# Macaron transformer block with FP4 feed-forward, eight cores: another layout and order of the first loads

### What does this kernel compute?

```python
def fp4_quant_dequant(x):            # blocks of 16 along the last dimension
    xb = x.reshape(shape[:-1] + (shape[-1] // 16, 16))
    scale = jnp.maximum(jnp.max(jnp.abs(xb), axis=-1, keepdims=True) / 6.0, 1e-12)
    xn = xb / scale
    idx = jnp.searchsorted(_MID, jnp.abs(xn))
    return (_GRID[idx] * jnp.sign(xn) * scale).reshape(shape)
def fp4_linear(x, w):
    return jnp.einsum('bsk,nk->bsn', fp4_quant_dequant(x), fp4_quant_dequant(w))
def ffn(x, w_gate, w_up, w_down):    # w_gate, w_up [352, 128], w_down [128, 352]
    h = silu(fp4_linear(x, w_gate)) * fp4_linear(x, w_up)
    return fp4_linear(h, w_down)
x = x + 0.5 * ffn(layernorm(x), w_gate, w_up, w_down)
x = x + attention(layernorm(x), w_qkv, w_o)   # 16 heads of 8, 4 key groups, L2 norm of q and k, rope, causal
x = x + 0.5 * ffn(layernorm(x), w_gate, w_up, w_down)   # x: [8, 512, 128], float32
```

### What was edited?

w_gate and w_up are loaded by one transfer each, as three chunks of 118 rows that start at rows 0, 117 and 234, one chunk row of 512 bytes to each partition and chunk; neighbouring chunks share one row, which is quantised twice. TensorE's three transposes write their 118 columns 117 apart, so the shared column is written twice with the same values, the rows come out in order, and `evac_w` reads and writes 352 columns in a row. Tile 0 of x is now the first transfer of ScalarE's queue, ahead of w_up; w_qkv and the rope tables follow there. Tiles 1 to 3 of x are three transfers on SyncE's queue behind w_gate, each with a semaphore of its own, and w_down and w_o follow. GpSimd's `rope_sin` waits for the tables as well.

```diff
--- before.py
+++ after.py
...
-    WP = -(-FF // FC)
+    STEP_ROWS = FF // FC
+    WP = FF - (FC - 1) * STEP_ROWS
...
-        l_x0, l_xrest, l_rope, l_wqkv, l_wo, l_gate, l_up, l_down, stored = (sem(n) for n in (
-            "x0_loaded", "xrest_loaded", "rope_loaded", "wqkv_loaded", "wo_loaded", "wgate_loaded", "wup_loaded",
+        l_rope, l_wqkv, l_wo, l_gate, l_up, l_down, stored = (sem(n) for n in (
+            "rope_loaded", "wqkv_loaded", "wo_loaded", "wgate_loaded", "wup_loaded",
...
+        l_x = [sem(f"x{t}_loaded") for t in range(NT)]
...
-        last_rows = lambda buf, n: cols(buf, n, FP)[WP - 1:WP].rearrange("p (c k) -> p c k", c=FC)
-        last_row = lambda w: w[FF - 1:FF, :].unsqueeze(1).to_broadcast([1, FC, P])
-
-        by_chunk = lambda ap, n: ap if n == 2 else ap.rearrange("k (c p) -> k p c", p=P)[:, 0:WP, :]
-        by_row = lambda ap, n: ap if n == 2 else ap[:, 0:FC * WP].rearrange("k (p c) -> k p c", c=FC)
+        three_rows = lambda w: bass.AP(w.tensor, w.offset, [[P, WP], [STEP_ROWS * P, FC], [1, P]])
+        rows_of = lambda buf, n: cols(buf, n, FP)[0:WP].rearrange("p (c k) -> p c k", c=FC)
+
+        w_cols = (FF, FF, FP)
...
         @block.sync
         def _(sp):
-            whole = FC * (WP - 1)
...
-            sp.dma_start(wraw[0:WP - 1, 0:FP], w_gate[0:whole, :].rearrange("(p c) k -> p (c k)", c=FC)).then_inc(l_gate, 16)
-            sp.dma_start(last_rows(wraw, 0), last_row(w_gate)).then_inc(l_gate, 16)
-            sp.dma_start(xd[:, 1:NT, :], xv[:, 1:NT, :]).then_inc(l_xrest, 16)
+            sp.dma_start(rows_of(wraw, 0), three_rows(w_gate)).then_inc(l_gate, 16)
+            for t in range(1, NT):
+                sp.dma_start(xd[:, t, :], xv[:, t, :]).then_inc(l_x[t], 16)
...
-            sp.dma_start(wqkv_sb[:, :], w_qkv).then_inc(l_wqkv, 16)
-            sp.dma_start(rope_sb[:, :], rope).then_inc(l_rope, 16)
...
             def rope_sin(t):
...
+                if t == 0:
+                    pool.wait_ge(l_rope, 16)
...
         @block.scalar
         def _(act):
             def load_weights():
-                whole = FC * (WP - 1)
-                act.dma_start(last_rows(wraw, 1), last_row(w_up)).then_inc(l_up, 16)
-                act.dma_start(x[:, 0:D], x_in[0:P, :]).then_inc(l_x0, 16)
-                act.dma_start(wraw[0:WP - 1, FP:2 * FP],
-                              w_up[0:whole, :].rearrange("(p c) k -> p (c k)", c=FC)).then_inc(l_up, 16)
+                act.dma_start(x[:, 0:D], x_in[0:P, :]).then_inc(l_x[0], 16)
+                act.dma_start(rows_of(wraw, 1), three_rows(w_up)).then_inc(l_up, 16)
+                act.dma_start(wqkv_sb[:, :], w_qkv).then_inc(l_wqkv, 16)
+                act.dma_start(rope_sb[:, :], rope).then_inc(l_rope, 16)
...
              def evac_w(n):
...
-                act.activation(by_row(cols(wT, n, FP), n), by_chunk(bank(W_BANK[n], FP), n), ACT.Copy,
+                act.activation(cols(wT, n, FP)[:, 0:w_cols[n]], bank(W_BANK[n], w_cols[n]), ACT.Copy,
...
              def block_max(q, n, *emptied):
...
-                    dve.wait_ge((l_gate, l_up, l_down)[n], (32, 32, 16)[n])
+                    dve.wait_ge((l_gate, l_up, l_down)[n], 16)
...
             def transpose_w(n, *emptied):
-                rows = (WP, WP, P)[n]
+                rows, step = ((WP, STEP_ROWS), (WP, STEP_ROWS), (P, P))[n]
...
-                    ins = pe.transpose(bank(W_BANK[n])[:, c * P:c * P + rows], cols(wq, n * FC + c, P)[0:rows],
+
+                    ins = pe.transpose(bank(W_BANK[n])[:, c * step:c * step + rows], cols(wq, n * FC + c, P)[0:rows],
...
             def transpose_x0(t, *emptied):
-                if t < 2:
-                    pe.wait_ge((l_x0, l_xrest)[t], 16)
+                pe.wait_ge(l_x[t], 16)
```

### What did one profiled run look like?

One profiled execution on the slowest core, in us unless ns is written; L12 is line 12 of the kernel. 1 busy time (PEld: TensorE's weight loads), 2 busy tenths in 40 slices (PEclk: granted clock), 3 DMA queues, 4 the chain that ended last, 5 costly groups with the idle time before them and its releaser, 6 DMA issues.

```text
span 75.8 us, 1426 instructions; the slowest of 8 cores (74.1 to 75.8 us)
## 1 busy us (share of the span) xinstructions
PE 65.2 (86%) x401; PEld 41.6 (55%) x401; DVE 55.8 (74%) x220; ACT 52.4 (69%) x131; POOL 43.2 (57%) x93
## 2 busy tenths in 40 slices
PE   0906997899899899879997999999999998599970
PEld 0905986555467669335453273256223576499960
DVE  0330799989999999999867457576437999999820
ACT  0341467854683899999999997999799347566330
POOL 5540279888749966649488950493244047674700
PEclk9999999999999999999999999999999999999999
DMA  0497100000000000000000000000000000000021
GB/s 5 114 172 202 36 0 0 0 0 0 4 4 0 13 0 0 0 0 0 0 0 0 0 0 0 13 0 0 0 0 0 0 9 0 0 0 0 29 75 35
DMA packets 1975, 1.35 MB, mean 18 GB/s; under 512 B 320, under 2 KB 1968, under 8 KB 1968
## 3 DMA queue, kind: packets, MB, share of 16 engines
q1 hardware_dynamic: 1688, 1.02, 5.4%
q10 hardware_dynamic: 280, 0.25, 1.8%
HBM read 1.00 MB, written 0.26 MB: 17 GB/s over the span
## 4 chain that ended last, share of the span: by engine, by line
PE 47%; DVE 17%; issue 15%; POOL 14%; ACT 3%; POOLq 0%; DVEq 0%
PE psum L936 13%; PE psum L924 6%; PE psum L878 5%; PE psum L841 4%; POOL wq L329 3%; PE psum L850 3%; PE psum L832 3%; POOL rstd L336 3%; POOL xq L329 2%; PE psum L944 2%; DVE psum L548 2%; DVE h L626 2%; POOL wa L323 2%; PE psum L818 2%; PE psum L824 1%
## 5 line engine op out<-in xcount | busy, mean ns | idle before, releaser
L507 ACT ACTIVATE probs<-psum 128x1024 f32<-128x1024 f32 x20 | 19.4, 1031 | 0.6 <-PE psum L924 0.6
L778 PE MATMUL psum<-ident 128*128 128x128 f32 x46 | 9.5, 346 | 1.9 <-POOL ident L309 1.9
L336 POOL TENSOR_TENSOR rstd<-vareps,half 128x1 f32<-128x1 f32 x8 | 4.4, 549 | 11.3 <-ACT square L464 11.3
L936 PE MATMUL psum<-probs,v_sb 128*32 128x512 f32 x80 | 10.2, 601 | 0.5 <-DVE o_tok L726 0.4
L778 PEld LDWEIGHTS psum<-ident 128*128 128x128 f32 x46 | 8.4, 256 | 2.4 <-POOL ident L309 1.9
L323 POOL TENSOR_TENSOR ha<-h,hinv 128x352 f32<-128x352 f32 (+2 forms) x10 | 6.6, 667 | 4.7 <-DVE hinv L558 4.5
L391 POOL TENSOR_SCALAR_AFFINE_SELECT probs<-probs 128x1024 f32<-128x1024 f32 x6 | 6.5, 1092 | 1.4 <-ACT probs L507 1.4
L832 PE MATMUL psum<-wT,xT 128*128 128x352 f32 (+2 forms) x20 | 6.8, 430 | 0.5 <-ACT xT L432 0.4
L924 PE MATMUL psum<-qT,kT 32*128 32x512 f32 x40 | 6.5, 493 | 0.7 <-DVE kT L585 0.7
L474 ACT ACTIVATE sg<-psum 128x352 f32<-128x352 f32 (+2 forms) x10 | 3.9, 402 | 3.9 <-PE psum L832 3.9
L329 POOL TENSOR_TENSOR hq<-ht,hscale 128x352 f32<-128x352 f32 (+2 forms) x8 | 5.0, 636 | 2.2 <-DVE ht L574 2.2
(11 more groups left out here) (130 smaller groups left out, 165.7 us busy)
## 6 DMA issues: line engine op xcount, KB each, us to landing
out<-x_out SPq DMA_DIRECT2D x4, 64.0 KB, 1.6
x<-x_in SPq DMA_DIRECT2D x1, 192.0 KB, 4.4
wraw<-in_L_ffn_w_down SPq DMA_DIRECT2D x1, 176.0 KB, 5.6
wraw<-in_L_ffn_w_gate SPq DMA_DIRECT2D x1, 175.5 KB
wraw<-in_L_ffn_w_up ACTq DMA_DIRECT2D x1, 175.5 KB
wqkv_sb<-in_L_attn_w_qkv SPq DMA_DIRECT2D x1, 96.0 KB, 5.3
x<-x_in ACTq DMA_DIRECT2D x1, 64.0 KB, 4.2
wo_sb<-in_L_attn_w_o SPq DMA_DIRECT2D x1, 64.0 KB, 4.8
```

The lines of the kernel that those rows point to most:

```text
L336: pool.tensor_tensor(rstd[:, u:u + 1], vareps[:, u:u + 1], half[:, 0:1], ALU.pow).then_inc(s_rstd.of(u), 1)
L507: act.activation(probs[:, at:at + PAIR * J * P], psum[:, first:first + PAIR * 512], ACT.Exp, scale=ATT_SCALE).then_inc(s_exp.of(n), 1)
L778: pe.matmul(bank(place, P), ident[:, :], ident[:, :], start=True, stop=True)
L936: ins = pe.matmul(bank(PV_BANK[t])[g * ROWS:(g + 1) * ROWS, :], cols(v_sb, kt * G + g, ROWS), group_probs(m, g), start=m == FIRST_STEP[t], ...
```

### How long did it take before?

| | before |
|---|---|
| median time of 3 runs, us | 77.09 (76.52 to 77.64) |
| time of the profiled execution, us | 77.48 |
| span of its slowest core (core 6), us | 75.8 |
| spans of the 8 cores, us | 74.1 to 75.8 |
| granted TensorE clock, mean | 1.000 |
| busy: PE, DVE, ACT, POOL, us | 65.2, 55.8, 52.4, 43.2 |
| HBM read by the core, MB | 1.00 |

### What did the forecast say?

The prediction took the start to be bound by the wait for tile 0 of x, followed by a dependent chain to the end: 77.09 - 1.1 = 76.0 us, with a range of 74.9 to 77.2 us.

### Did it help?

Run time went up by 8.6%.

The changed kernel takes 83.70 us (median of 4 runs, 83.50 to 83.76) against 77.03 us before. The ratio is 1.086, with a 95% interval of 1.078 to 1.094: 6.7 us slower, where 76.0 us was forecast. Ratios compare the executions within 1.5% of the fastest of their kernel, as a few take longer at a lower granted clock.

The account below looks back on a forecast made before the run.

Parts of the forecast that it names:

- At the start the kernel waits above all for tile 0 of x: Kernel start: w_gate is there at 3.33 us, but TensorE stands until tile 0 of x lands at 6.37 us.
- x can land up to 1.34 us sooner: ScalarE's queue: x issued at 0.81 instead of 2.15 us lands by 5.03 us; about 1.1 us taken after a 0.2 us deduction.
- w_gate may land an us later: Weight loads in 354 pieces of 512 bytes: w_gate lands at about 4.4 us, still ahead of x.
- w_up is read later than it lands: Load of w_up: not read before 8.70 us, or about 7.6 us with the shift, which should be after its landing.
- The chain is dependent work to the end, so nearly all of it should arrive there: From tile 0 to the kernel's end: nearly all of the 1.1 us arrives, 77.09 to 76.0 us.
- The way to the other side: Smaller pieces fill the transfer engines; w_up, tile 1 or w_down lands about 1.6 us late: 78.7 us; slower by over 2%: 0.07.

### Why was the prediction wrong?

The main cause of the 6.7 us is the number of partitions in the two weight loads. Loads of 118 partitions are carried by 2 of the 16 transfer engines, those of 117 before by 13. On the slowest core w_gate was read at 10.12 us instead of 3.33 and w_up at 14.81 us instead of 8.70, and the 6.1 us at w_up are as much as the growth of the span (75.8 to 81.8 us). Two runs show it from both sides. Issuing the same 512-byte pieces as 112 and 6 partitions brought the changed kernel to 75.2 us, ratio 0.975 (0.970 to 0.980). Issuing the old 1,536-byte pieces as 106 partitions (2 engines) and 11, with equal packets in all, delayed w_up to 12.18 us in the old kernel, which took 83.85 us in its one run. That this time is so near to the changed kernel's is luck: its cores end at 79.5 to 79.7 us where TensorE's first product of the feed-forward took 0.86 us, and at 81.1 to 82.1 us where it took 1.54 us.

So of the 6.1 us at w_up, 3.5 us came with two engines and the old pieces. The other 2.6 us fit the pieces of 512 bytes on those two engines (40 GB/s where the larger ones had 50, an estimate). Over many engines the small pieces cost nothing that shows.

Step by step:

- **"At the start the kernel waits above all for tile 0 of x": right for the slowest core, but it was not the only wait near.** In the old kernel with tile 0 issued first, it was read at 4.01 us instead of 6.37, and the time did not change (0.992 to 1.003 of before): w_up at 7.78 us and tile 1 took over the wait. In the old kernel's slowest core w_up was read at 8.70 us without a wait, and the prediction took that for slack; the row shows only when VectorE was ready. Three other cores of the same trace did wait for w_up, until 7.56 to 8.06 us, so there was hardly any slack for a shift of 1.1 us.
- **"x can land up to 1.34 us sooner", 1.1 us taken: mis-sized, both ways.** In the old kernel with tile 0 first it was read 2.4 us sooner (4.01 us), and with the new layout spread over more engines 2.6 us sooner (3.75 us). The 4.22 us from issue to landing, which the prediction carried over, belonged to one core: tile 0 was read at 4.49 to 6.37 us on the eight cores of the old kernel. In the changed kernel it was read only 0.44 us sooner, at 5.93 us, most likely because it shared the two engines that were full of weights.
- **"w_gate may land an us later", and w_up is read later than it lands: the step that failed.** The prediction charged the new layout for the size of its pieces, and asked how busy the sixteen engines were as a group (75% at 6 to 8 us). It never asked how many of them a load of 118 partitions uses. w_gate was read 6.8 us later, not 1, and w_up 6.1 us later, with a wait. The size of the pieces mattered only on the two engines: with as many pieces over more engines the transfers moved 251 GB/s from 2 to 4 us and w_up was read at 6.54 us.
- **"The chain is dependent work to the end, so nearly all of it should arrive there": right for a shift of w_up, while TensorE's speed stayed the same.** The 6.1 us at w_up came out as 6.0 us of span, and with the loads spread w_up read 2.2 us sooner (6.54 us) came out as 2.3 us of span (73.5 us) and 2.0 us of time. A shift of tile 0 alone did not arrive, as said above. And with w_qkv and the rope tables back on SyncE's queue w_up came at the same time as in the changed kernel (14.85 us), but the span was 2.0 us longer (83.8 us).
- **The way to the other side, "78.7 us" because the small pieces fill the transfer engines: right in direction, wrong in cause and size.** The engines as a group were not full: they were 14% busy from 2 to 6 us and again from 12 to 14 us. Two of them carried both weights.
- **The queues were not discussed as a cost.** ScalarE was held for 7.89 us in the issue of w_qkv, but that followed from the two engines (0.35 us with the loads spread). With w_qkv and the tables put back on SyncE's queue the kernel was slower still, 85.7 us. On its slowest core TensorE had stood still for 4.96 us, and its first product of the feed-forward took 1.54 us instead of 0.86.

What stays open: how much of the 2.0 us that the change gives with its loads spread belongs to tile 0 first, to w_up second on its queue without the 1.27 us issue of a last row, and to the three loads of x. The swap of tile 0 alone gives none of it. Why the issue of a later load stops while each weight puts 177 pieces of 512 bytes on each of two engines, and didn't with 53 of 1,536 bytes, is open. So is whether TensorE's lower speed in three of the runs comes from where its filler products fall, as no run moved them alone.

### What carries over to other kernels?

Factor the number of partitions of every load before its bytes. In every run here the packets and shares fit the largest divisor up to 16: two engines for 118 and for 106 partitions, 13 for 117, 16 for 112. A cut at a multiple of 16 with a small rest (112 + 6) costs one more issue for each load and here turned an 8.6% loss into a 2.5% gain. In a profile, the sign is an engine that waits for a transfer while the DMA share stands at some two sixteenths (0.14 here).

A load that is read without a wait on the slowest core may be waited for on another, so look at all eight before calling it slack. Freeing the first wait may hand the time to the next. And two kernels with equal times (83.70 and 83.85 us here) needn't have lost them in the same way: compare the landings too.

### What did the runs show of the hardware?

- At a share of 0.14 two engines carried 40 GB/s in pieces of 512 bytes and 50 GB/s in pieces of mostly 1,536 bytes; 251 GB/s were reached in pieces of mostly 512 bytes with a share of 0.96.
- The two weight loads of 354 pieces on two engines held up later issues on both queues: three loads of x took 4.94 us to issue on SyncE's queue and w_qkv 7.89 us on ScalarE's, against 1.30 and 0.35 us with the weights spread. ScalarE computed nothing meanwhile. With 53 pieces of 1,536 bytes on each of the two engines no issue was held up like that.
- A transfer's issue is not a fixed price: the one-partition load of the last row of w_up took 1.13 to 1.32 us to issue on ScalarE's queue, tile 0 of x 0.36 to 0.41 us.
- After TensorE had stood still for 4.96 us, the pair of 128x352 pieces took 1.54 instead of 0.86 us on a core whose recorded clock read 1.00 throughout, while a core of the same run with a record of 0.50 from 14 to 16 us took 0.86 us for it. The duration of equal products is the safer sign.
